# A four-layer block on one core: delta rule with its rates apart, a triangular inversion by columns on two engines, weights loaded a stage earlier, attention's tiles in another order

## The chip, the core and the metric

The kernel runs on one core of one Trainium2 chip. Its engines are TensorE (PE, with its weight load PEld), VectorE (DVE), ScalarE (ACT), GpSimd (POOL) and SyncE (SP, which here only issues DMAs); sixteen DMA engines move data. The metric is the device time of one launch in microseconds, lower is better.

## What is computed

The reference takes x of [4, 512, 256] in float32 and adds four layer-normalised branches, one after the other:

```
x = x + ln(delta_rule(ln(x)));  x = x + ln(mixture_of_experts(ln(x)))
x = x + ln(causal_attention(ln(x)));  x = x + ln(gated_ffn_with_2_of_4(ln(x)))

# delta rule, 16 heads of 16, rate beta = sigmoid(x Wb) for each token and head:
S = S + k (beta (v - S^T k))^T ;  o = S^T q
```

The experts are 64 with the 6 best taken for each token, and one shared. Attention has 16 heads of 16 with rotary positions. The feed-forward layer keeps two of each four values.

## The kernel before

The kernel is written phase by phase. Each phase has a block with a program for each engine, and each block ends in a barrier of all engines, SP among them, then a clearing of semaphores and a second barrier (`give_back`, L115). So no engine begins a phase before every engine, SP too, has reached the end of its program in the phase before. The 2048 tokens are 16 tiles of 128.

The delta rule is done in chunks of C = 16 tokens: 32 chunks for each of 4 sequences and 16 heads. `phase_delta_project` (L257) makes q, k, v and beta; `kvb` holds k, v, beta and a pad column for each token and head, KVW = 34 floats. `phase_delta_layout` (L355) normalises k and q (L394, L398 on VectorE), turns them on TensorE (L417), copies k back into `kvb` on GpSimd (L437), and SP writes `kvb` to DRAM in four DMAs (L444). `phase_delta_scores` (L465) has SP issue 64 DMAs that read it back to `mkv` with tokens of a chunk on partitions (L484), while TensorE makes the scores of the 32 chunks (L529) and VectorE takes them with a mask (L505, L507). Then VectorE waits for all 64 and multiplies `att` by beta, which came with them (L513). `phase_delta_invert` (L536) turns the 256 matrices of 16 by 16 of each partition group, so that a partition holds 16 whole matrices, and inverts them on VectorE: for each row i a product over all earlier rows (L614) and a sum over its innermost axis (L617). Then TensorE turns the result back (L579) and VectorE multiplies it by beta (L622). `phase_delta_wy` (L626), `phase_delta_chain` (L715) and `phase_delta_out` (L813) follow.

Each later phase that needs weights issues their DMA at its own start, and TensorE waits for it before its first instruction (L278, L838, L998, L1535, L1713, L1933). `phase_update` (L214) adds a branch to x between phases and issues no DMA. `phase_attention` (L1656) walks the 16 query tiles in `order` (L1687): for each sequence its tiles t = 3, 2, 1, 0. A tile's steps are 4, one for each group of 4 heads; its scores, exponents and values span t + 1 blocks of 128 keys, in three stages of a software pipeline that run 0, 2 and 4 steps late. VectorE finds the maxima of a step (L1735, L1742), and the scores of the next step wait for them (L1810). `phase_ffn` is L1900.

## Time and profile before

| | us |
|---|---|
| median of the three runs | 1691.95 (1691.03 to 1692.84) |
| the profiled execution | 1705.32 |
| its span in the trace | 1703.6 |
| TensorE busy | 1266.4 (74%) |
| VectorE busy | 900.2 (53%) |
| ScalarE busy | 567.1 (33%) |
| GpSimd busy | 608.1 (36%) |

The page gives, in this order, the busy time of each engine, forty slices of the span, the DMA queues, the chain that ended last, and the costliest groups of instructions with what they waited for. The shares are means over stages with very different limits, so the table by windows is the better view: it gives the busy time of each engine in a stretch, TensorE's granted clock as a share of 2.4 GHz (0.50 is 1.2 GHz), and the DMA engines' share.

### The profile page before, as it was taken

The page shows a single profiled execution, that of the slowest core. Times are in us where ns is not written, and L with a number is a line of the kernel's source. Part 1 is how long each engine was busy: PE and PEld are TensorE (multiplying, and loading weights), DVE is VectorE, ACT ScalarE, POOL GpSimd, SP SyncE. Part 2 cuts the span into 40 slices and gives each one's busy share as a digit, 9 for nine tenths or more (in the row PEclk, how much of TensorE's full clock was granted, in tenths as well). Part 3 has the DMA queues.
Part 4 walks back from the last instruction along what each step waited for, and adds up shares of the span by engine and source line. Part 5 has one row for each costly group of instructions (what it writes and reads, how often), then busy time and mean ns, then how long its engine had stood idle before and what let it go on. Part 6 is the DMA issues. An engine that isn't in the chain of part 4 may idle for free. (4 is left out here: it accounts for less than half of the span.)

```text
span 1703.6 us, 50838 instructions
## 1 busy us (share of the span) xinstructions
PE 1266.4 (74%) x17045; PEld 900.3 (53%) x17046; DVE 900.2 (53%) x3040; ACT 567.1 (33%) x1477; POOL 608.1 (36%) x668
## 2 busy tenths in 40 slices
PE   4755105887544839999999992496999999289994
PEld 2445104775332317777777771264666756156663
DVE  3464595645889004454444444644455544366664
ACT  3521001433431103333333330342443435333333
POOL 0010101364137735666666662451111111134443
PEclk9955555998756959999999996695988969599997
DMA  2079700000013769999998666000000000100001
GB/s 79 0 127 65 130 0 3 0 1 6 1 59 133 255 207 277 241 230 236 231 233 197 108 101 172 20 1 7 2 1 2 2 1 2 74 1 0 0 0 49
DMA packets 120954, 138.70 MB, mean 81 GB/s; under 512 B 43680, under 2 KB 105504, under 8 KB 120608
## 3 DMA queue, kind: packets, MB, share of 16 engines
q1 hardware_dynamic: 67920, 78.75, 19.2%
q0 software_dynamic: 27648, 34.21, 12.1%
q10 hardware_dynamic: 25296, 24.59, 4.9%
q8 instruction: 51, 0.84, 0.2%
q14 instruction: 39, 0.32, 0.1%
HBM read 140.88 MB, written 56.38 MB: 116 GB/s over the span
## 5 line engine op out<-in xcount | busy, mean ns | idle before, releaser
L1319 POOL DMA_INDIRECT sum_dram<-ex_y,ex_idx x160 | 249.2, 1558 | 162.0 <-DVE ex_y L1438 105.5
L1379 PE MATMUL ex_p_gv<-ex_w,ex_xt 128*128 x640 | 217.3, 462 | 0.0
L1390 PE MATMUL ex_p_y<-ex_w,ex_ht 128*128 x640 | 164.1, 379 | 0.0
L1433 DVE TENSOR_TENSOR ex_h<-ex_sg,ex_p_gv 128x176 f32<-128x176 f32 x160 | 54.1, 338 | 183.6 <-ACT ex_sg L1412 183.6
L1390 PEld LDWEIGHTS ex_p_y<-ex_w,ex_ht 128*128 128x128 f32 x640 | 121.4, 190 | 41.6
L1770 ACT ACTIVATE at_pt<-at_p_r 128x1024 f32<-128x1024 f32 (+3 forms) x128 | 90.0, 704 | 133.2 <-PE at_p_r L1846 127.7
L1723 POOL TENSOR_SCALAR_AFFINE_SELECT at_pt<-at_pt 128x512 f32<-128x512 f32 x64 | 40.8, 637 | 252.6 <-ACT at_pt L1770 252.6
L1379 PEld LDWEIGHTS ex_p_gv<-ex_w,ex_xt 128*128 128x128 f32 x640 | 109.9, 192 | 34.5 <-issue 0.9
L1846 PE MATMUL at_p_r<-at_q,ad_kt 32*128 32x128 f32 x1280 | 123.6, 330 | 3.2 <-DVE ad_qa L1742 3.0
L1735 DVE TENSOR_REDUCE at_off<-at_p_r 128x2 f32<-128x768 f32 (+2 forms) x96 | 66.1, 689 | 97.5 <-PE at_p_r L1815 97.2
L1846 PEld LDWEIGHTS at_p_r<-at_q,ad_kt 32*128 32x128 f32 x1280 | 97.6, 220 | 28.8 <-issue 17.7
L1149 POOL DMA_INDIRECT xs_dram<-ro_rows,ro_posu x96 | 93.7, 976 | 49.2 <-issue 27.5
L1417 ACT ACTIVATE ex_ht<-ex_p_h 128x256 f32<-128x256 f32 x160 | 61.5, 384 | 124.6 <-PE ex_p_h L1356 124.6
L1412 ACT ACTIVATE ex_sg<-ex_p_gv 128x176 f32<-128x176 f32 x160 | 50.8, 318 | 116.7 <-PE ex_p_gv L1379 116.7
L1438 DVE TENSOR_SCALAR ex_y<-ex_p_y,ex_score 128x256 f32<-128x256 f32 x160 | 77.3, 483 | 17.0 <-PE ex_p_y L1390 11.0
L1815 PE MATMUL at_p_r<-ad_kt,ad_qt 32*128 32x384 f32 (+3 forms) x512 | 71.0, 579 | 16.7 <-DVE ad_qa L1742 9.9
L1362 PE MATMUL ex_p_x<-cst,ex_xs 128*128 128x128 f32 x320 | 61.9, 276 | 28.7 <-DMA ex_xs<-xs_dram 28.7
L1407 ACT ACTIVATE ex_xt<-ex_p_x 128x256 f32<-128x256 f32 x160 | 60.4, 378 | 29.9 <-issue 29.0
L461 POOL TENSOR_TENSOR dw_tbd<-att,cst 128x256 f32<-128x256 f32 x32 | 24.1, 755 | 118.0 <-PEq L690 72.7
L1995 POOL TENSOR_TENSOR ff_ef<-ff_cm 128x512 bf16<-128x512 bf16 x16 | 18.4, 1152 | 123.5 <-DVE ff_cm L1967 123.5
L2069 PE MATMUL ff_p_g<-ff_wgu,ff_xt 128*128 128x512 f32 x128 | 62.3, 610 | 0.0
L1742 DVE CUSTOM_DVE_ANT_0 at_junk<-at_p_r,cst,at_off 128x128 bf16<-128x128 f32 x192 | 59.8, 349 | 3.4
(264 smaller groups left out, 2677.0 us busy)
## 6 DMA issues: line engine op xcount, KB each, us to landing
ex_w<-in_w_x SPq DMA_DIRECT2D x160, 608.0 KB
ex_xs<-xs_dram ACTq DMA_DIRECT2D x160, 134.5 KB, 4.0
xs_dram<-zeros SPq DMA_DIRECT2D x65, 134.5 KB, 3.1
kvb_dram<-kvb SPq DMA_DIRECT2D x4, 1088.0 KB
mkv<-kvb_dram SPq DMA_DIRECT2D x64, 68.0 KB
sum_dram<-zeros SPq DMA_DIRECT2D x8, 538.0 KB, 5.2
cb_more<-sum_dram SPq DMA_DIRECT2D x8, 512.0 KB
sum_dram<-ex_y,ex_idx POOLq DMA_INDIRECT x160
```

Source lines behind the costliest of these rows:

```text
L1149: pool.indirect_dma_start(xs_dram, bass.IndirectOffsetOnAxis(posu[:, n, k:k + 1], 0), rows[:, n, :], None).then_inc(sent, 16)
L1319: pool.indirect_dma_start(sum_dram[k % NS], bass.IndirectOffsetOnAxis(idx[k % YB][:, 0:1], 0), y[k % YB][:, :], None, compute_op=ALU.add). ...
L1362: last = pe.transpose(p_x[k % 2][:, c * P:(c + 1) * P], xs[:, k % NB, c * P:(c + 1) * P], st.c("ident"))
L1379: last = pe.matmul(p_gv[k % 2][:, 0:2 * FE], xt[:, k % 2, c, :], w_[:, ds(w, 1), c * 2 * FE:(c + 1) * 2 * FE].rearrange("p o f -> p (o f)" ...
L1390: last = pe.matmul(p_y[k % 2][:, 0:D], ht[:, k % 2, c, :], w_[:, ds(w, 1), own].rearrange("p o f -> p (o f)"), start=c == 0, stop=c == KF - 1)
L1417: act.activation(ht[:, k % 2], p_h[k % 2][:, 0:KF * P].rearrange("p (c t) -> p c t", c=KF), ACT.Copy).then_inc(ht_ok, 1)
L1438: dve.tensor_scalar(y[k][:, :], p_y[k % 2][:, 0:D], score[:, k, :], None, ALU.mult).then_inc(y_ok, 1)
L1735: dve.tensor_reduce(off[:, k % 2, 2 * half:2 * half + 2], bank[:, :, 0:t * P], AX.X, ALU.max).then_inc(off_ok, 1)
L1770: act.activation(pt[:, i % PB, 2 * half:2 * half + 2, 0:(t + 1) * P], turned_bank(i, half)[:, :, 0:(t + 1) * P], ACT.Exp).then_inc(exp_ok, 1)
L1815: last = pe.matmul(score_bank(i, half)[:, j, 0:(t + 1) * P], ad.qt[own, m, n * P:(n + 1) * P], ad.kt[own, m, b * L:b * L + (t + 1) * P], s ...
L1846: last = pe.matmul(bank[:, j, c * P:(c + 1) * P], ad.kt[own, m, lo:lo + P], q1[own, i % QB, :], start=True, stop=True)
L2069: last = pe.matmul(bank[:, :], xt[:, u, c, :], wgu[:, c, m, j * 512:(j + 1) * 512], start=c == 0, stop=c == KD - 1)
```

## The change

- `KVW` is 32: beta is no longer in `kvb`. It has a tile of its own, [128, 16, 16]. In the layout phase GpSimd spreads it over a tile `bx` for each of the 16 token tiles (one operation of 128x256), TensorE turns it with the constant `heads` (two multiplications of 8 columns), and ScalarE writes `rates`, once with plus and once with minus sign, at the end.
- The 64 DMAs back to `mkv` are issued by SP at the end of the layout phase, behind the write to DRAM. Only ScalarE waits for them, at the start of `phase_delta_wy`. The scores phase multiplies by minus beta in place of the mask; L513 and its wait go.
- The inversion goes by columns: for each column m it multiplies by row m and adds to all rows below, both as operations of two operands. Eleven of a partition's sixteen matrices are VectorE's, five are GpSimd's. TensorE turns back four rows at a time, as soon as both engines have them.
- Weights are loaded one phase earlier: by SP in the load phase, the chain phase, and the three update phases.
- Attention's `order` is t = 3 of all four sequences, then t = 2, 1, 0; 64 multiplications in bf16 of 128x128 stand ahead of it on TensorE, and the weight `wo` is waited for at its first use. The feed-forward phase waits for its two weights at first use.
- `y` is one buffer for the whole kernel.

The diff, cut to its core:

```diff
-KVW = 2 * DH + 2
+KVW = 2 * DH
...
+    def load(self, sp):
+        whole = self.tile[tuple(slice(None) for _ in self.tile.shape)]
+        sp.dma_start(whole, self.source).then_inc(self.ld, 16)
...
+def phase_load(nc, st, x_in, cst_in, wall):
...
+            wall.load(sp)
...
+        @block.sync
+        def _(sp):
+            for w in ahead:
+                w.load(sp)
...
-        @block.sync
-        def _(sp):
-            sp.dma_start(wall[:, :, :], w_in).then_inc(w_ld, 16)
-            sp.wait_ge(w_ld, 16)
-
         @block.vector
         def _(dve):
-            dve.memset(kvb[:, :, :, KVW - 1:KVW], 0.0).then_inc(pad_ok, 1)
             dve.memset(zeros[:, :], 0.0).then_inc(pad_ok, 1)
...
+            pe.sem_inc(bt_ps, 2)
             with pe.Fori(0, TB) as tb:
                 for b in range(B):
                     n, u = tb * B + b, b % 2
+                    pe.wait_ge(bx_ok, n + 1)
+                    for hg in range(HG):
+                        last = pe.matmul(p_b[:, b * HG + hg, ds(tb * CT, CT)], bx[:, u, hg * HP:(hg + 1) * HP, :],
+                                         st.c("heads"), start=True, stop=True)
+                    last.then_inc(bt_ps, 1)
...
+            act.wait_ge(bt_ps, NT + 2)
+            for k, sign in enumerate((1.0, -1.0)):
+                act.activation(rates[:, k].rearrange("p (c g) -> p c g", g=G), p_b[:, :, :].rearrange("p g c -> p c g"),
+                               ACT.Copy, scale=sign * DH ** 0.5).then_inc(rate_ok, 1)
...
+                    pool.wait_ge(bt_ps, n + 1)
+                    pool.tensor_tensor(bx[:, u], beta[:, ds(t, 1), :].rearrange("p o h -> p (o h)").unsqueeze(2)
+                                       .to_broadcast([P, H, C]),
+                                       st.c("eye16").unsqueeze(1).to_broadcast([P, H, C]), ALU.mult).then_inc(bx_ok, 1)
...
             sp.wait_ge(st_d, 16 * TB)
+            back = kvb_dram.rearrange("(b c j) (g h) w -> h j c b g w", b=B, j=C, g=HG)
+            for h in range(HP):
+                for b in range(B):
+                    for hg in range(HG):
+                        sp.dma_start(mkv[h * C:(h + 1) * C, :, b * HG + hg, C:C + KVW],
+                                     back[h, :, :, b, hg, :]).then_inc(mkv_ld, 16)
...
-        @block.sync
-        def _(sp):
-            rows = kvb_dram.rearrange("(b c j) (g h) w -> h j c b g w", b=B, j=C, g=HG)
-            for h in range(HP):
-                for b in range(B):
-                    for hg in range(HG):
-                        sp.dma_start(mkv[h * C:(h + 1) * C, :, b * HG + hg, C:C + KVW],
-                                     rows[h, :, :, b, hg, :]).then_inc(ld_d, 16)
-            sp.wait_ge(ld_d, 16 * HP * G)
...
-                                  st.c("mask_a").unsqueeze(1).to_broadcast([P, G, C]), ALU.mult).then_inc(a_out, 1)
+                                  rates[:, 1, ds(G * n, G)].unsqueeze(2).to_broadcast([P, G, C]),
+                                  ALU.mult).then_inc(a_out, 1)
...
-            dve.wait_ge(a_out, NC_)
-            dve.wait_ge(ld_d, 16 * HP * G)
-            dve.tensor_tensor(att[:, :, :].rearrange("p j (c g) -> p j c g", g=G),
-                              att[:, :, :].rearrange("p j (c g) -> p j c g", g=G),
-                              mkv[:, :, :, C + 2 * DH].unsqueeze(1).to_broadcast([P, C, NC_, G]),
-                              ALU.mult).then_inc(scaled, 1)
...
+    DV = HC - 5
...
-            pe.wait_ge(rows, C - 1)
             pe.wait_ge(one, C)
-            for half in range(2):
-                pe.wait_ge(out_a, (half + 1) * NB // 2)
-                pe.wait_ge(out_v, (half + 1) * NB // 2)
-                for ib in range(NB):
+            pe.wait_ge(out_a, NB)
+            pe.wait_ge(out_v, NB)
+            for ib in range(NB):
+                pe.wait_ge(rows, ib * JB + JB - 1)
+                pe.wait_ge(pool_rows, ib * JB + JB - 1)
+                for half in range(2):
                     for i in range(JB):
                         last = pe.transpose(bank[half * NB + ib][:, i, :],
                                             tt[:, ib * JB + i, half * HP:(half + 1) * HP, :], st.c("ident"))
                     last.then_inc(back, 1)
+
+        def eliminate(eng, hc, products, rows):
+            for m in range(C - 1):
+                below = C - 1 - m
+                terms = prod[:, hc, 0:below, 0:m + 1]
+                shape = [P, hc.stop - hc.start, below, m + 1]
+                if m > 0:
+                    eng.wait_ge(rows, m)
+                eng.tensor_tensor(terms, au[:, hc, m + 1:C, m].unsqueeze(3).to_broadcast(shape),
+                                  tt[:, m, hc, 0:m + 1].unsqueeze(2).to_broadcast(shape), ALU.mult).then_inc(products, 1)
+                eng.wait_ge(products, m + 1)
+                rest = tt[:, m + 1:C, hc, 0:m + 1].rearrange("p i h j -> p h i j")
+                eng.tensor_tensor(rest, rest, terms, ALU.add).then_inc(rows, 1)
...
+            pool.wait_ge(out_a, NB)
+            pool.wait_ge(out_v, NB)
+            pool.wait_ge(one, C)
+            eliminate(pool, slice(DV, HC), pool_products, pool_rows)
...
-            for i in range(1, C):
-                terms = prod[:, :, 0:i, 0:i]
-                if i > 1:
-                    dve.wait_ge(rows, i - 1)
-                dve.tensor_tensor(terms, au[:, :, i, 0:i].unsqueeze(2).to_broadcast([P, HC, i, i]),
-                                  tt[:, 0:i, :, 0:i].rearrange("p m h j -> p h j m"), ALU.mult).then_inc(products, 1)
-                dve.wait_ge(products, i)
-                dve.tensor_reduce(tt[:, i, :, 0:i], terms, AX.X, ALU.add).then_inc(rows, 1)
+            eliminate(dve, slice(0, DV), products, rows)
             for n in range(2 * NB):
-                half, ib = n // NB, n % NB
+                ib, half = n // 2, n % 2
                 dve.wait_ge(back, n + 1)
-                beta = mkv[:, :, :, C + 2 * DH].rearrange("p c g -> p (c g)")[:, half * P:(half + 1) * P]
-                dve.tensor_tensor(att[:, ib * JB:(ib + 1) * JB, half * P:(half + 1) * P], bank[n][:, :, :],
-                                  beta.unsqueeze(1).to_broadcast([P, JB, P]), ALU.mult).then_inc(b_out, 1)
-
-
-def phase_delta_wy(nc, st, kqt, mkv, att, xt):
+                dve.tensor_tensor(att[:, ib * JB:(ib + 1) * JB, half * P:(half + 1) * P], bank[half * NB + ib][:, :, :],
+                                  rates[:, 0, half * P:(half + 1) * P].unsqueeze(1).to_broadcast([P, JB, P]),
+                                  ALU.mult).then_inc(b_out, 1)
...
+            act.wait_ge(mkv_ld, 16 * HP * G)
...
-            pe.wait_ge(w_ld, 32)
+            pe.wait_ge(wo.ld, 16)
...
+    WARM = 64
...
-        order = [b * TB + t for b in range(B) for t in reversed(range(TB))]
+        order = [b * TB + t for t in reversed(range(TB)) for b in range(B)]
...
-            pe.wait_ge(w_ld, 16)
+            for _ in range(WARM):
+                pe.matmul(p_m[:, 0:P], st.cb[:, 0, :], st.cb[:, 2, :], start=True, stop=True)
...
+                    if n == 0:
+                        pe.wait_ge(wo.ld, 16)
...
+                pe.wait_ge(wgu.ld, 16)
...
+                pe.wait_ge(wd.ld, 16)
...
+        y = sb(ctx, "y", [P, NT, D])
```

## Rows read from the trace of the kernel before

**Rows 1.** Table by windows of the delta rule's stages: us, busy of each engine, clock, DMA.

```profile
113.50:155.60 42.10, 34.34 (x2048) 32.61 (x2048) 26.78 (x96) 13.23 (x32) 0.00 (x0) 0.50 1.53 65
184.40:193.00 8.60, 0.00 (x0) 0.01 (x1) 7.84 (x1) 0.00 (x0) 0.02 (x1) 0.50 0.00 0
199.40:259.50 60.10, 0.00 (x0) 0.00 (x0) 59.09 (x30) 0.00 (x0) 0.00 (x0) 0.53 0.12 45
259.50:269.80 10.30, 6.08 (x32) 5.84 (x32) 8.23 (x8) 0.00 (x0) 0.00 (x0) 0.67 0.00 0
```

**Rows 2.** Timeline of SyncE's DMA issues: start us, length us, issues (xcount).

```profile
113.51 4.73 SPq L484 DMA_DIRECT2D mkv<-kvb_dram  x7
113.51 65.44 SPq L484 DMA_DIRECT2D mkv<-kvb_dram  x64
```

**Rows 3.** Timeline of the end of the layout stage, [idle before <-releaser] at the end.

```profile
107.21 0.62 DVE L394 TENSOR_TENSOR dl_kq<-kvb,norms 128x256 f32 x1
...
108.01 0.42 POOL L437 COPY kvb<-dl_kq 128x256 f32 x1 [0.45 <-DVE dl_kq L394]
...
109.62 0.45 ACT L375 ACTIVATE kqt<-dl_p_t 128x128 f32 x2 [0.43 <-PE dl_p_t L417]
```

**Rows 4.** Timeline of two stretches in which VectorE and GpSimd work on SBUF.

```profile
272.32 0.76 POOL L461 TENSOR_TENSOR dw_tbd<-att,cst 128x256 f32<-128x256 f32 x1 [0.79 <-PE dw_p_w L699]
272.41 0.95 DVE L461 TENSOR_TENSOR dw_wkd<-dw_wc,cst 128x256 f32<-128x256 f32 x1 [3.49 <-ACT dw_wc L663]
...
340.64 0.43 DVE L461 TENSOR_TENSOR dw_wkd<-dw_wc,cst 128x256 f32<-128x256 f32 x1 [0.39 <-ACT dw_wc L663]
```

**Rows 5.** Groups of instructions by line: busy us, mean ns, idle before.

```profile
L614 DVE TENSOR_TENSOR di_prod<-di_au,di_tt 128x16 f32<-128x16 f32 (+14 forms) x15 | 36.1, 2407 | 0.6
L617 DVE TENSOR_REDUCE di_tt<-di_prod 128x16 f32<-128x16 f32 (+14 forms) x15 | 23.0, 1532 | 0.5
L461 POOL TENSOR_TENSOR dc_km<-mkv,cst 128x256 f32<-128x256 f32 x32 | 19.9, 621 | 23.5 <-PE dc_p_r L809 17.4 <-PEq L791 6.1
L1577 POOL TENSOR_TENSOR ap_ka<-ap_rc,ap_rs 128x128 f32<-128x128 f32 x16 | 8.3, 516 | 0.0
```

**Rows 6.** Timeline of five starts of stages, with what was waited for.

```profile
22.06 1.12 PE L313 MATMUL dp_p_t<-cst,dp_xn 128*128 128x128 f32 x4 [22.06 <-DMA w_qkvb<-in_w_dp]
...
413.28 3.78 PE L904 MATMUL do_p_ms<-do_sq,cst 128*128 128x512 f32 x4 [4.41 <-DMA do_onw<-in_onw]
...
1159.03 2.09 PE L1815 MATMUL at_p_r<-ad_kt,ad_qt 32*128 32x512 f32 x8 [6.80 <-DMA at_wo<-in_wo_a]
...
1475.69 0.73 DVE L1950 TENSOR_SCALAR ff_xn<-x_res,mean_var,rstd 128x256 f32<-128x256 f32 x2
1485.41 0.66 PE L2060 MATMUL ff_p_t<-cst,ff_xn 128*128 128x128 f32 x2 [28.19 <-DMA ff_wd<-in_w_down]
```

**Rows 7.** Timeline of attention's copy at_o, one for each tile, ScalarE.

```profile
1251.53 0.60 ACT L1779 ACTIVATE at_o<-at_p_o 128x512 f32<-128x512 f32 x1 [1.93 <-PE at_p_o L1857]
1271.10 0.60 ACT L1779 ACTIVATE at_o<-at_p_o 128x512 f32<-128x512 f32 x1 [1.51 <-PE at_p_o L1857]
1286.49 0.60 ACT L1779 ACTIVATE at_o<-at_p_o 128x512 f32<-128x512 f32 x1 [1.08 <-PE at_p_o L1857]
1298.48 0.60 ACT L1779 ACTIVATE at_o<-at_p_o 128x512 f32<-128x512 f32 x1 [0.65 <-PE at_p_o L1857]
1318.64 0.60 ACT L1779 ACTIVATE at_o<-at_p_o 128x512 f32<-128x512 f32 x1 [2.25 <-PE at_p_o L1857]
```

**Rows 8.** Table by windows of attention, columns as in rows 1.

```profile
1158.00:1198.00 40.00, 32.88 (x257) 21.45 (x260) 18.08 (x61) 10.43 (x14) 2.03 (x4) 0.50 0.02 6
1302.00:1326.00 24.00, 22.19 (x177) 13.72 (x177) 13.82 (x47) 7.09 (x13) 2.55 (x4) 0.64 0.01 2
```

**Rows 9.** Timeline of two multiplications in bf16 in the routing stage.

```profile
517.80 0.21 PE L1176 MATMUL ro_p_r<-ro_cum,cst_bf 128*128 128x64 bf16 x1 [0.94 <-DVE ro_prod L1069]
517.83 0.24 PE L1178 MATMUL ro_p_r<-ro_sel,cst_bf 128*128 128x64 bf16 x1
```

More of the change, by code:

```diff
@@ L107, in c, with __init__ @@
         return self.cst[:, _C[name][0]:_C[name][1]]
+class Weights:
+    def __init__(self, nc, ctx, name, shape, source):
+        self.tile = ctx.enter_context(nc.sbuf_tensor(f"w_{name}", shape, F32))
+        self.ld = ctx.enter_context(nc.semaphore(f"w_{name}_loaded"))
+        self.source = source
+    def load(self, sp):
+        whole = self.tile[tuple(slice(None) for _ in self.tile.shape)]
+        sp.dma_start(whole, self.source).then_inc(self.ld, 16)
 def opener(nc, ctx, phase):
@@ L352, in _, with phase_delta_layout @@
             pipeline(act, NT, 2, (0, take_xt), (1, take))
-def phase_delta_layout(nc, st, qr, kvb, norms, kqt, kvb_dram):
+def phase_delta_layout(nc, st, qr, kvb, beta, norms, kqt, kvb_dram, mkv, rates, mkv_ld):
     with ExitStack() as ctx:
@@ L533, in _, with phase_delta_invert @@
             pipeline(pe, NC_, 2, (0, scores))
-def phase_delta_invert(nc, st, mkv, att, zeros, xs_dram, sum_dram, zero_sem):
+def phase_delta_invert(nc, st, rates, att, zeros, xs_dram, sum_dram, zero_sem):
     JB = 4
@@ L712, in _, with phase_delta_chain @@
             pipeline(pe, NC_, 4, (0, w_part), (1, x_part))
-def phase_delta_chain(nc, st, mkv, xt, ot):
+def phase_delta_chain(nc, st, mkv, xt, ot, ahead):
     N = 2 * DH + C
@@ L739, in phase_delta_chain, with _ @@
         block = ctx.enter_context(nc.Block())
+        @block.sync
+        def _(sp):
+            for w in ahead:
+                w.load(sp)
         @block.gpsimd
@@ L1154, in _ @@
         def _(pe):
[L1155 removed]
+            pe.wait_ge(wr.ld, 16)
             def transposes(n, u):
@@ L1168, in logits @@
                 for c in range(KD):
-                    last = pe.matmul(p_l[u % 2][:, 0:NE], xt[:, u % 2, c, :], wr[:, c, :], start=c == 0, stop=c == KD - 1)
+                    last = pe.matmul(p_l[u % 2][:, 0:NE], xt[:, u % 2, c, :], wr.tile[:, c, :], start=c == 0, stop=c == KD - 1)
                 last.then_inc(l_ps, 1)
@@ L1895, in _, with phase_ffn @@
                     for g in range(HG):
-                        last = pe.matmul(p_m[:, 0:D], on[:, g, :], wo[:, g, :], start=g == 0, stop=g == HG - 1)
+                        last = pe.matmul(p_m[:, 0:D], on[:, g, :], wo.tile[:, g, :], start=g == 0, stop=g == HG - 1)
                     last.then_inc(y_ps, 1)
-def phase_ffn(nc, st, wgu_in, wd_in, y):
+def phase_ffn(nc, st, wgu, wd, y):
     FQ = FF // 4
@@ L2171, in build @@
-        y = sb(ctx, "y", [P, NT, D])
         with ExitStack() as attention:
             ad = AttentionData(nc, attention)
-            phase_attention_project(nc, st, ad, w_at)
-            phase_attention(nc, st, ad, wo_a, y)
-        phase_update(nc, st, y, "up3")
-        phase_ffn(nc, st, w_gu, w_down, y)
+            wo = Weights(nc, attention, "attention_out", [P, HG, D], wo_a)
+            with ExitStack() as project:
+                wqkv = Weights(nc, project, "attention", [P, KD, 3 * D], w_at)
+                phase_update(nc, st, y, "up2", (wqkv, wo))
+                phase_attention_project(nc, st, ad, wqkv)
```

140 lines of the change are left out of this document (59 added, 81 removed).

## The prediction

> **What bounds the kernel now.** Nearly every stage waits for the one before it (a barrier of all engines ends each), so I read the kernel as a sum of stages: first the forty slices, then the table by windows for each stretch that the diff touches, then the timeline at the ends of those stretches, and the waits for what was late. Five things are to be seen. The scores stage takes 42.1 us from 113.5, then all engines stand still until 184.4 for the DMAs back to `mkv`, then one VectorE operation of 7.84 us and a barrier fill the 8.6 us to 193.0 [rows 1]. SP issues those 64 DMAs without a pause for 65.44 us; the first seven took 4.73 us, so what sets the later 1.0 us each is how fast the DMA engines empty the queue [rows 2]. The inversion is 60.1 us of VectorE alone [rows 1]. Five stages begin with a wait for a weight, the longest 10 us [rows 6]. Attention is TensorE at two clocks [rows 7, 8].
>
> **The reload to mkv, moved.** Before, its issue ran beside the scores. Now SP issues it in the layout block, and the barrier at that block's end wants SP too: the scores can't start until the last of 64 is issued. Layout's compute ends at 110.1 [rows 3]; SP's first issue, behind the write to DRAM, began at 113.5 [rows 2]. At the old pace the last issue ends 65.4 us later, and with 0.9 us of barrier the scores begin at about 179.8. They take 42.1, the 28.8 us of standing still and the 8.6 with L513 go, and 0.9 of barrier leads to 222.8 where 193.0 was: +29.8. What hides this issue before is the scores stage itself; that cover is given up, while the landing of the last DMAs (6.4 us behind the last issue) becomes hidden. Each row is now 128 bytes, not 136; in proportion the 65.4 would be 61.6. I take half of that, since nothing says that the pace goes by bytes: +28. Bounds: 4.73 / 7 = 0.68 us each for all 64 gives 43.3 us and +7.7; the old pace gives +29.8 [rows 1, 2].
>
> A page speaks to that pace: the Trainium skill, "DMA: Bandwidth & Descriptors", section "How a descriptor splits into AXI transactions", says that a descriptor that doesn't start at a multiple of 256 bytes also fetches the bytes below its start. Rows of 136 bytes start anywhere and often cross such a boundary, rows of 128 never cross; by that rule the pace could rise by much more than the bytes fall.
>
> **Beta through TensorE.** GpSimd gets one operation of 128x256 with two SBUF inputs for each of 16 tiles. GpSimd did this shape in 0.62 to 0.76 us [rows 4, 5]. It has the time, but not beside VectorE: where GpSimd ran one for 0.76 us from 272.32, VectorE's operation of the same kind, begun at 272.41, took 0.95 and ended 0.28 behind GpSimd's end; without GpSimd it took 0.43 [rows 4]. So one waits for the other. In the layout loop VectorE's multiplication is on the path, and it already takes 0.62 beside a GpSimd copy of 0.42 [rows 3]. I take 0.5 us for each pair of tiles from that and 0.25 from two more small multiplications on TensorE: 8 x 0.75 = +6, bounds 0 and 8 x 1.5 = +12. The two ScalarE copies at the end lie under SP's issue: 0. All of this stands ahead of SP's issue, so it counts in full.
>
> **Inversion by columns.** Elements of one operation are matrices x (15 - m)(m + 1); summed over m that is 680 for each matrix, against 1240 by rows. VectorE before: 36.1 us for products, 23.0 for sums of 16 x 1240 = 19840 elements, 1.8 and 1.2 ns each [rows 5]. Now VectorE has 2 x 11 x 680 = 14960 elements. Innermost reads are of neighbours, unlike the old product, so I take 1.2 ns: 18 us, plus 30 starts of 0.16 (0.43 less 256 elements at 1.04 ns) = 4.7; alone 22.7. GpSimd has 2 x 5 x 680 = 6800 elements: between (621 ns for 256) 2.4 and (516 for 128, in short rows) 4.0 ns [rows 5], starts included; I take 2.6, 17.7 us. If the two ran side by side the longer would count: 23 to 27 us. But all these operations read two SBUF operands, and rows 4 show that such a pair goes one after the other with only the start (0.15) overlapped. Each engine has 30 operations in a chain, so they alternate: 18 + 17.7 = 36 us (28 to 45). Against 60.1: -24. On VectorE alone the same work would be 10880 x 2 x 1.2 + 4.7 = 31 us, so the five matrices on GpSimd gain nothing by this reading. The turning back: three quarters of it now lie inside the elimination, and VectorE's eight operations, 8.23 us on rates 200 bytes apart [rows 1], should take 0.69 each (8 x 0.69 = 5.5) from dense ones: 10.3 becomes 6.4, -3.9.
>
> The rule behind this is in the Trainium skill, "SBUF — State Buffer", section "Who interferes with whom": a VectorE instruction with two SBUF inputs contends with a GpSimd instruction that reads SBUF, and the later one waits. It speaks against the split; the pair in rows 4 agrees.
>
> **Weights a stage earlier.** The project stage begins at 22.06 behind its weight; normalised x is there some 1.8 us before: -1.8. The output stage waits 2 us beyond ScalarE's first square: -2. Routing -0.4. Feed-forward: TensorE begins at 1485.41, its input is there at 1475.69 + 0.41 = 1476.1: -9.2 [rows 6]. The new issues, 0.3 to 0.4 us each, are SP's in phases where SP has nothing else, and the loads (3 MB at most) have 13 us of update phase to land in: 0. In the attention projection the first input was late anyway: 0. Scores' and `wy`'s own work doesn't change.
>
> **Attention.** (a) `wo` isn't waited for: 1159.03 becomes about 1156.2. In its place stand 64 bf16 multiplications of 128x128. Two of 128x64 start 0.03 apart [rows 9]; twice the width 0.06, at half the clock 0.12: 64 x 0.09 = 6, bounds 2 and 18. Net +3. (b) The order. Copies `at_o` are one tile apart: 19.57, 15.39, 11.99 and 20.16 us for four steps each [rows 7]. The first three have stages of mean length 3.5, 2.5 and 1.5 blocks, so a step costs 4.89, 3.85, 3.00 us; by a line through them 5.4, 4.4, 3.4 and 2.6 for 4, 3, 2, 1 blocks. The fourth has long scores over short values: mean 2.5, yet 5.04 a step, as TensorE waits for VectorE's maxima, and there its clock falls to a mean of 0.64 [rows 8]. The new order puts equal lengths together: 16 x (5.4 + 4.4 + 3.4 + 2.6) = 253 us against 4 x 67.1 = 268, and some 10 us of slow stretches in the middle have no cause left: -25. (c) The first 40 us run at 0.50 [rows 8]. The multiplications ahead may lift the clock, but then come two steps in which TensorE mostly waits for maxima, as it did where the clock fell before; I expect low clock as before, and now it falls on steps of full length, two steps at 9 us in place of 5.3: +8. Sum: 3 - 25 + 8 = -14, bounds +10 (the short tiles at the end go slow as well) and -28 (all of it at full clock).
>
> **The sum.** 28 + 6 - 24 - 3.9 - 1.8 - 2 - 0.4 - 9.2 - 14 = -21.3. The profiled execution took 1705.3 us (span 1703.6), 13.4 over the median of the runs; taken off that it is 1684.0, and off the median of 1691.95 it is 1670.7, which is the forecast.
>
> **The rivals.**
> - *The reload drains faster* since its rows are aligned. For: they are the only small packets of the kernel, and each takes far longer than its bytes explain (64 x 512 packets on 16 engines in 65.4 us is 32 ns for 136 bytes). Against: no row with aligned small packets. At 0.68 us each: 1650. The page named above is the reason to give it a fifth.
> - *The engines share SBUF without waiting*: elimination 24, 12 us less: 1659. Rows 4 speak against it.
> - *Attention stays at full clock* from its first step: 14 us less: 1657. Against it is the fall in rows 8 at 92% busy.
> - *Slower than before*: attention's tiles of four blocks stay at low clock. Place: steps 2 to 18. Price: TensorE's work of a step, about 5 us, doubles, so 4 us for each step beyond the two counted; before, low clock lasted 40 us with TensorE almost full. It decides from seven more slow steps (28 us); with ten, 1711.
> - *The reload is hidden all the same* (the block's end doesn't hold the others for SP): 65 us less, 1605. At 110.1 all engines but SP were done, and they waited until 113.5 for SP [rows 2, 3].
>
> **Chances.** Forecast 0.5, fast drain 0.2, no contention 0.08, full clock 0.1, slower 0.1, hidden 0.02. The range takes in fast drain and the bounds of elimination and attention: 1640 to 1697. A measurement of this kernel can tell about 0.2% (3.4 us) from no change: faster 0.84, within it 0.05, slower 0.11.
>
> **What would show it.** SP's 64 issues end at about 183 and scores begin behind them; a scores window of 42 us; elimination of 36 us in which VectorE's and GpSimd's operations interleave and each lasts longer than alone; copies `at_o` 21 us apart for the second and third tile; the first window of attention at 0.50; TensorE in the feed-forward stage within 1 us of its first input. The forecast fails by the reload's pace first, then by attention's clock, then by GpSimd's cost for short rows.

## The result and the profile after

| | us | runs |
|---|---|---|
| before, same chip | 1692.17 median (1691.03 to 1692.84) | 4 |
| after | 1641.18 median (1639.35 to 1643.58) | 4 |
| ratio | 0.970, 95% interval 0.9683 to 0.9717 | |
| profiled execution after | 1641.08, span 1639.4, mean clock 0.86 | |

The kernel is 51.0 us faster, where 21.3 were forecast: the direction held, the size was 2.4 times as large, and the time stands at the lower edge of the range. The two profiled executions differ by 64.6 us up to the last stage's last VectorE operation (1691.0 and 1626.4), since that of before was 13 us over its own median; the run `b0_before` below shows where.

The stages, by the starts of the first or last operation of each in the timelines of both profiles:

| step | before | after | difference | forecast |
|---|---|---|---|---|
| start to layout's first multiplication | 80.4 | 79.2 | -1.2 | -1.8 |
| layout (to its last copy to kqt) | 29.4 | 36.8 | +7.4 | +6 |
| reload and scores (to the inversion's first transpose) | 83.2 | 98.3 | +15.1 | +28 |
| inversion, ahead of the elimination | 6.4 | 7.8 | +1.4 | 0 |
| elimination, turning back, start of `wy` | 71.6 | 38.0 | -33.6 | -27.9 |
| `wy`, chain, output, first update | 202.4 | 197.8 | -4.6 | -2 |
| routing, experts, combine, second update | 612.6 | 613.9 | +1.3 | -0.4 |
| attention projection and attention | 366.7 | 326.3 | -40.4 | -14 |
| third update to the feed-forward's first multiplication | 32.7 | 22.1 | -10.6 | -9.2 |
| feed-forward | 205.6 | 206.2 | +0.6 | 0 |

Table by windows of the changed kernel, columns as in [rows 1]: SyncE's issue with all engines idle, scores, elimination, turning back.

```profile
118.00:174.40 56.40, 0.00 (x0) 0.00 (x0) 0.03 (x1) 0.00 (x0) 0.00 (x0) 0.50 1.57 72
174.40:213.00 38.60, 29.59 (x2048) 27.34 (x2048) 27.09 (x96) 13.23 (x32) 0.00 (x0) 0.68 0.10 5
222.00:253.80 31.80, 5.86 (x25) 4.78 (x26) 30.74 (x31) 0.00 (x0) 29.23 (x30) 0.53 0.17 66
253.80:259.00 5.20, 1.90 (x8) 1.50 (x8) 4.37 (x8) 0.00 (x0) 0.00 (x0) 0.50 0.00 0
```

Timelines of the changed kernel: the 64 reload issues [rows 2], the pair in the layout loop with TensorE's work behind it [rows 3], the longest step of the elimination, and the feed-forward's start [rows 6].

```profile
118.28 55.03 SPq L481 DMA_DIRECT2D mkv<-kvb_dram  x64
...
112.78 0.79 POOL L462 TENSOR_TENSOR dl_bx<-beta,cst 128x256 f32<-128x256 f32 x1
113.02 0.84 DVE L413 TENSOR_TENSOR dl_kq<-q_raw,norms 128x256 f32 x1
...
113.72 1.02 PE L430 MATMUL dl_p_b<-cst,dl_bx 128*128 128x8 f32 x4
...
114.59 1.09 PE L438 MATMUL dl_p_t<-cst,dl_kq 128*128 128x128 f32 x4
...
236.15 1.42 DVE L613 TENSOR_TENSOR di_prod<-di_au,di_tt 128x704 f32<-128x704 f32 x1
236.90 1.32 POOL L613 TENSOR_TENSOR di_prod<-di_au,di_tt 128x320 f32<-128x320 f32 x1
...
1419.72 0.74 DVE L1957 TENSOR_SCALAR ff_xn<-x_res,mean_var,rstd 128x256 f32<-128x256 f32 x2
1420.18 0.69 PE L2065 MATMUL ff_p_t<-cst,ff_xn 128*128 128x128 f32 x2 [18.93 <-DVE ff_xn L1957]
```

The reader is to see four things. The 56.4 us in which only the DMA engines work are the price of the reload in the layout block, as forecast in kind. A round of the layout loop (two token tiles, eight rounds in all) takes 4.50 us where it took 3.59, which makes the 7.4 us. Its VectorE multiplication, started 0.24 behind GpSimd's, takes 0.84 for its usual 0.42, but it ends at 113.86, and TensorE's transposes of its result begin only at 114.59: ahead of them stand the small multiplications with beta, from 113.72. So it is these, 0.87 us of each round, that lengthen the path, and not VectorE's wait. In the elimination both engines are busy for 31.8 us, and neither is fast. The feed-forward's first multiplication stands 0.46 behind its input's start, not 9.7.

Attention, table by windows, from its first multiplication: the first 50 us and the rest, of the kernel before and then of the changed one (columns as in [rows 1]); behind them the timeline of four copies `at_o` of the changed one, one for each tile [rows 7].

```profile
1159.00:1209.00 50.00, 43.83 (x434) 29.80 (x434) 24.62 (x90) 15.72 (x24) 3.82 (x6) 0.59 0.01 2
1209.00:1444.70 235.70, 227.20 (x2808) 152.29 (x2807) 126.43 (x560) 102.99 (x209) 35.68 (x56) 0.88 0.01 2
1444.70:1452.70 8.00, 7.23 (x50) 4.11 (x50) 1.11 (x3) 2.80 (x8) 1.27 (x2) 0.55 0.01 2
```

```profile
1147.50:1197.50 50.00, 43.72 (x585) 29.35 (x583) 32.46 (x103) 20.15 (x28) 5.07 (x8) 0.86 0.01 2
1197.50:1390.10 192.60, 190.42 (x2639) 130.16 (x2635) 117.75 (x540) 97.00 (x199) 33.63 (x53) 1.00 0.01 2
```

```profile
1183.12 0.60 ACT L1792 ACTIVATE at_o<-at_p_o 128x512 f32<-128x512 f32 x1 [0.95 <-PE at_p_o L1871]
1203.32 0.60 ACT L1792 ACTIVATE at_o<-at_p_o 128x512 f32<-128x512 f32 x1 [1.73 <-PE at_p_o L1871]
1223.51 0.60 ACT L1792 ACTIVATE at_o<-at_p_o 128x512 f32<-128x512 f32 x1 [1.73 <-PE at_p_o L1871]
1242.41 0.60 ACT L1792 ACTIVATE at_o<-at_p_o 128x512 f32<-128x512 f32 x1 [1.51 <-PE at_p_o L1871]
```

The mean granted clock c of a window says how long the clock stood at its lower level, 1.2 GHz: 2 x (1 - c) of the window. Before that is 41 + 57 + 7 = 105 us of attention, after it is 14; the shares have two digits, so such a sum is good to some 2 us. Half of it, 52 us before and 7 after, is the most that can be lost at half the clock: where TensorE waits for another engine, less is lost.

### The profile page after: what moved, and what is told of

Same layout as the page of the kernel before. It is cut to its first block and busy times, and to the rows that moved or that the text cites. A ratio compares the mean times of both kernels' runs of the same rounds, so it can differ in the third digit from the quotient of the medians.

```text
span 1639.4 us, 51223 instructions
## 1 busy us (share of the span) xinstructions
PE 1241.5 (76%) x17173; PEld 892.9 (54%) x17174; DVE 863.3 (53%) x3038; ACT 567.6 (35%) x1479; POOL 648.0 (40%) x714
## 5 line engine op out<-in xcount | busy, mean ns | idle before, releaser
L1783 ACT ACTIVATE at_pt<-at_p_r 128x1024 f32<-128x1024 f32 (+3 forms) x128 | 89.9, 703 | 98.3 <-PE at_p_r L1860 92.5
L1860 PE MATMUL at_p_r<-at_q,ad_kt 32*128 32x128 f32 x1280 | 107.4, 295 | 0.2 <-ACT at_pt L1783 0.2
L1442 ACT ACTIVATE ex_ht<-ex_p_h 128x256 f32<-128x256 f32 x160 | 61.3, 383 | 124.4 <-PE ex_p_h L1381 122.0
L1860 PEld LDWEIGHTS at_p_r<-at_q,ad_kt 32*128 32x128 f32 x1280 | 83.4, 190 | 22.3 <-issue 14.8
L549 PE MATMUL ds_p_s<-ds_kq,ds_kbd 32*32 32x32 f32 x2048 | 29.6, 220 | 67.3 <-ACT ds_kq L517 62.9
L549 PEld LDWEIGHTS ds_p_s<-ds_kq,ds_kbd 32*32 32x32 f32 x2048 | 27.3, 133 | 69.8 <-issue 69.1
L2075 PE MATMUL ff_p_g<-w_gate_up,ff_xt 128*128 128x512 f32 x128 | 62.7, 614 | 0.0
L1829 PE MATMUL at_p_r<-ad_kt,ad_qt 32*128 32x512 f32 (+3 forms) x512 | 56.8, 501 | 6.4 <-DVE ad_qa L1755 6.1
```

Source lines behind the costliest of these rows:

```text
L1442: act.activation(ht[:, k % 2], p_h[k % 2][:, 0:KF * P].rearrange("p (c t) -> p c t", c=KF), ACT.Copy).then_inc(ht_ok, 1)
L1783: act.activation(pt[:, i % PB, 2 * half:2 * half + 2, 0:(t + 1) * P], turned_bank(i, half)[:, :, 0:(t + 1) * P], ACT.Exp).then_inc(exp_ok, 1)
L1860: last = pe.matmul(bank[:, j, c * P:(c + 1) * P], ad.kt[own, m, lo:lo + P], q1[own, i % QB, :], start=True, stop=True)
L2075: last = pe.matmul(bank[:, :], xt[:, u, c, :], wgu.tile[:, c, m, j * 512:(j + 1) * 512], start=c == 0, stop=c == KD - 1)
```

## The experiments

| kernel | median us | runs | before beside it | ratio, 95% interval | attention us | at low clock, us |
|---|---|---|---|---|---|---|
| after (first measurement) | 1641.2 | 4 | 1692.2 | 0.970 (0.9683 to 0.9717) | 250.6 | 14 |
| a0, after again | 1640.8 | 4 | 1694.6 | 0.9656 (0.958 to 0.9731) | 251.3 | 14 |
| b0, before again | 1694.2 | 1 | 1694.6 | | 283.5 | 77 |
| a3, no warm-up | 1642.2 | 4 | 1705.8 | 0.9646 (0.9577 to 0.9715) | 251.8 | 20 |
| a4, old order | 1660.9 | 4 | 1705.8 | 0.9757 (0.9702 to 0.9813) | 271.0 | 47 |
| a7, neither | 1681.2 | 4 | 1694.6 | 0.9899 (0.9823 to 0.9975) | 293.8 | 105 |
| a8, first two tiles old, no warm-up | 1644.4 | 4 | 1692.0 | 0.9716 (0.9653 to 0.9779) | 259.2 | 37 |
| a1, elimination on VectorE | 1640.7 | 4 | 1705.8 | 0.9623 (0.9566 to 0.9681) | 250.7 | |
| a5, reload beside scores | 1604.3 | 4 | 1705.8 | 0.9423 (0.9369 to 0.9476) | 250.6 | |
| c1, both of these | 1583.6 | 4 | 1692.0 | 0.9343 (0.9293 to 0.9393) | 252.0 | |

Six more were run once each: a2 1632.7, a6 1642.0, b2 1693.8, d1 1654.2, d2 1644.6 and d3 1654.2 us.

Attention is the stretch from its first multiplication to its last transpose of `at_o`; low clock is worked out from the windows as above. Single executions of the kernel before lay between 1685.8 and 1717.8 us beside these runs, the changed one's between 1636.2 and 1646.4, so kernels are compared by their stages too; the stages and the low clock are each from one profiled execution.

### Attention: order or warm-up

`a3_warm0` (base: the changed kernel, as for all but b0 and b2):

```diff
-    WARM = 64
+    WARM = 0
```

> The changed kernel without the 64 bf16 multiplications ahead of attention. Theory warm-up (they are why attention now reaches 1.00 at about 1167 and not 40 us in): attention's first windows stay at 0.50 for some 40 us again, about 20 us more of low clock at half speed, 5 us saved at the start: 5 to 12 us slower. Rival (the order of the tiles is the reason, two long tiles now stand first): the clock rises where it does now, and the kernel is some 5 us faster.

Measured: 1642.2 us, ratio 0.9646 (0.9577 to 0.9715). Low clock rose from 14 to 20 us, attention by 1.2, and its first multiplication came 0.8 us behind the projection's last operation where it came 5.8 behind. Neither theory: with the new order the 64 multiplications are paid and give nothing that these times can tell.

`a4_old_order`:

```diff
-        order = [b * TB + t for t in reversed(range(TB)) for b in range(B)]
+        order = [b * TB + t for b in range(B) for t in reversed(range(TB))]
```

> The changed kernel with attention's old order of tiles (each batch from its longest tile to its shortest), the 64 multiplications kept. Theory (each turn from a short tile to the next batch's long one lowers the clock): three stretches of 0.50 to 0.70 come back near the turns, 7 to 14 us each, and the kernel is 15 to 30 us slower; the first 20 us are as now. Rival (most of attention's gain is the warmer start): slower by under 8 us, of which equal stage lengths are the reason, with the clock at 1.00 at the turns.

`a7_warm0_old` has both edits.

> The changed kernel with both edits of attention undone: old order, no multiplications ahead. With the old order alone undone attention took 271.0 us, with the warm-up alone undone 251.8 (5 us saved ahead of it), with neither 250.6; the kernel before took 293.7. Theory (the warm-up matters with the old order, where the second tile is short): attention takes about 290 and the first 40 us are at 0.50, so 15 to 20 us slower than with the warm-up. Rival (the first stretch of the profiled execution before was a chance of that execution): about 271 to 275, and the first stretch at 0.50 is no longer than some 20 us.

Windows of a3, a4 and a7, first 50 us of attention and the rest:

```profile
1147.00:1197.00 50.00, 43.84 (x551) 29.06 (x551) 31.58 (x102) 20.12 (x28) 4.61 (x8) 0.80 0.01 2
1197.00:1390.80 193.80, 191.59 (x2671) 130.92 (x2667) 118.67 (x542) 97.06 (x200) 34.09 (x54) 1.00 0.01 2
```

```profile
1143.50:1193.50 50.00, 43.60 (x590) 30.01 (x588) 30.38 (x118) 20.52 (x33) 5.71 (x9) 0.86 0.01 2
1193.50:1406.50 213.00, 203.73 (x2658) 136.31 (x2654) 120.64 (x533) 98.00 (x200) 33.60 (x53) 0.94 0.01 2
```

```profile
1145.80:1195.80 50.00, 43.82 (x433) 29.82 (x434) 24.61 (x90) 15.71 (x24) 3.82 (x6) 0.59 0.00 1
1195.80:1431.60 235.80, 227.27 (x2810) 152.35 (x2809) 126.35 (x560) 103.09 (x209) 35.69 (x56) 0.88 0.01 2
```

Undoing the order costs 19.7 us (1660.9 against 1641.2), undoing both 40: for a7 the theory held in each number (293.8 us, 41 us low at the start, 20.3 us over a4). The two edits are not a sum. With the old order the warm-up is worth 20 us, with the new one nothing.

How much of this is clock can be read from the copies `at_o`, since most tiles lie wholly at the upper level. Of a4, from its start; then the first one of a7:

```profile
1177.78 0.60 ACT L1792 ACTIVATE at_o<-at_p_o 128x512 f32<-128x512 f32 x1 [0.92 <-PE at_p_o L1871]
...
1205.17 0.60 ACT L1792 ACTIVATE at_o<-at_p_o 128x512 f32<-128x512 f32 x1 [0.66 <-PE at_p_o L1871]
1221.08 0.60 ACT L1792 ACTIVATE at_o<-at_p_o 128x512 f32<-128x512 f32 x1 [1.07 <-PE at_p_o L1871]
1240.64 0.60 ACT L1792 ACTIVATE at_o<-at_p_o 128x512 f32<-128x512 f32 x1 [1.51 <-PE at_p_o L1871]
...
1268.03 0.60 ACT L1792 ACTIVATE at_o<-at_p_o 128x512 f32<-128x512 f32 x1 [0.66 <-PE at_p_o L1871]
1288.53 0.60 ACT L1792 ACTIVATE at_o<-at_p_o 128x512 f32<-128x512 f32 x1 [2.02 <-PE at_p_o L1871]
```

```profile
1190.44 0.60 ACT L1792 ACTIVATE at_o<-at_p_o 128x512 f32<-128x512 f32 x1 [0.92 <-PE at_p_o L1871]
```

The tile at a turn takes 15.91 us at the upper level (1205.17 to 1221.08) and 20.50 when the clock falls (1268.03 to 1288.53). With every tile of a4 compared in this way with its like at the upper level, the low clock behind the start costs 12.6 us; in a7 it is 25, in b0 15. From attention's first multiplication to the first copy it is 34.3 us in a4 and 44.6 in a7, so the longer low stretch at the start costs 10.3. Of the 20.4 us between a4 and the changed kernel's attention, 8 are then left for the order itself; at the upper level one tile of each length takes 62.9 us together in the old order (15.9, 19.6, 15.4 and 12.0) and 60.4 in the new one (20.2, 16.8, 13.5 and 9.8). Of the 33 us between b0 and the changed kernel, 25 are clock and 8 are order.

`b0_before` is the kernel before, unchanged.

> The kernel before once more, for its profile. Its profiled execution took 13.4 us over the median of its other runs. Theory (that excess lies in attention's clock): attention takes 275 to 285 us here where it took 293.7, and every other stage agrees within 1 to 2 us. Rival (it lies in the delta rule's stages at low clock, scores or wy): attention takes 293 again.

1694.2 us; attention took 283.5, and from its end to the feed-forward's last operation the stages agree within 1.4 us. Of the 13.4 us that the first profiled execution lay over its median, attention was 10.2. I had taken them off the total, but had read attention's cost from that execution.

`a0_after_again`:

> The changed kernel once more, beside the kernels of this call. Nothing is left out. The first measurement was 1641.2 us with attention's pass from first multiplication to last in 250.6. Theory (the clock at the start of attention is the same in each execution of this order): within 3 us of 250.6 again. Rival (it depends on the moment at which a fall meets the clock's steps): attention longer by 10 us or more, with a first stretch of 40 us at 0.50 as before.

1640.8 us, ratio 0.9656 (0.958 to 0.9731), attention 251.3, 14 us low: the new order's clock repeats.

`a8_first_two_old`:

```diff
-    WARM = 64
+    WARM = 0
+        order = [3, 2] + [n for n in order if n not in (3, 2)]
```

> The changed kernel without the 64 multiplications, in a mixed order: the first two tiles as in the old order (four blocks, then three of the same batch), the rest by length as in the new one. Old order without them took 293.8 us for attention, new order without them 251.8. Theory A (the second tile decides how long the first low stretch lasts): 40 us at 0.50 at the start and none later, attention 265 to 272. Theory B (the first stretch goes by chance or by what came before): no more than 22 us at 0.50 and attention at about 252.

1644.4 us, ratio 0.9716 (0.9653 to 0.9779). The first low stretch was 33 us of the first 50 (clock 0.67; a3 had 20, a7 41), attention 259.2. The second tile accounts for about 13 of the 21 us of low clock between a3 and a7 at the start. Attention's time lies between the two theories: under the 265 to 272 of A, over the 252 of B.

`d1_vector_pause`:

```diff
             for k in range(STEPS):
+                if k == 28:
+                    for part in range(6):
+                        if part > 1:
+                            dve.wait_ge(paused, part - 1)
+                        dve.memset(pause[:, part % 2, :], 0.0).then_inc(paused, 1)
```

> The changed kernel with one pause put into VectorE's stream in the middle of attention: ahead of the maxima of step 28 (the last tile but one of four blocks or the first of three, clock at 1.00 for some 70 us by then) it clears a scratch tile six times, about 1.2 us each, so TensorE has to wait some 4 to 6 us for the maxima. In the new order TensorE is busy 9.8 of every 10 us and the clock stays at 1.00; at the turns of the old order it is busy 7.9 of 10, waiting for VectorE, and 0.50 follows for 10 to 20 us. Theory (waiting for VectorE is what lowers the clock): 0.50 for 10 us or more behind the pause and attention of 250.6 + 5 + at least 5 = 261 or more. Rival (it is the short blocks, or the length of the kernel so far, not the wait): the clock stays at 1.00, attention 253 to 257.

Windows of a turn of the old order in b0 (the next long tile's scores begin at about 1231):

```profile
1229.00:1232.00 3.00, 3.00 (x42) 1.82 (x42) 1.27 (x9) 1.78 (x5) 0.46 (x1) 1.00 0.00 0
1232.00:1235.00 3.00, 2.68 (x27) 1.31 (x21) 2.63 (x7) 0.96 (x4) 0.67 (x2) 1.00 0.02 5
1235.00:1238.00 3.00, 2.23 (x22) 0.91 (x21) 2.33 (x10) 0.52 (x2) 0.60 (x1) 1.00 0.00 0
1238.00:1241.00 3.00, 1.95 (x14) 0.81 (x14) 1.81 (x9) 0.77 (x3) 0.63 (x1) 0.90 0.00 0
1241.00:1244.00 3.00, 3.00 (x28) 1.99 (x24) 2.38 (x6) 0.00 (x0) 0.00 (x0) 0.50 0.00 0
...
1250.00:1253.00 3.00, 3.00 (x41) 1.98 (x39) 2.33 (x6) 1.48 (x2) 0.00 (x0) 0.89 0.02 5
```

and of the pause in d1:

```profile
1281.00:1284.00 3.00, 2.77 (x45) 1.71 (x45) 2.46 (x3) 1.25 (x2) 0.64 (x1) 1.00 0.00 0
1284.00:1287.00 3.00, 0.00 (x0) 0.00 (x0) 2.46 (x3) 0.54 (x2) 0.00 (x0) 0.68 0.00 0
1287.00:1290.00 3.00, 0.00 (x0) 0.00 (x0) 2.75 (x4) 0.00 (x0) 0.00 (x0) 0.50 0.00 0
1290.00:1293.00 3.00, 2.48 (x16) 2.07 (x16) 1.70 (x9) 0.78 (x1) 0.00 (x0) 0.50 0.02 5
1293.00:1296.00 3.00, 3.00 (x36) 1.55 (x36) 1.80 (x6) 0.03 (x1) 0.64 (x1) 0.61 0.00 0
1296.00:1299.00 3.00, 2.96 (x35) 1.93 (x33) 1.43 (x7) 2.06 (x4) 0.22 (x1) 1.00 0.00 0
```

In b0 TensorE's busy time falls from 3.00 to 1.95 of 3 us while VectorE works on the long tile's maxima; then the clock is at 0.50, though TensorE is busy again. In d1 a wait for VectorE in the middle of the new order brings the clock down as well, so a wait of 6.8 us is enough. Attention took 259.5 us, under the 261 of the theory: 6.8 us without work and about 2 of slow work, since the clock was back 5 us after TensorE was. In both cases the lower level lasted 10.2 us. In d1 it began 1.3 us into the pause, so half of it fell on idle time; in b0 it began behind the last of four waits of 0.3 to 0.7 us each, so all of it fell on work.

That the short waits of a turn are what lowers the clock is not shown by this. In a4 the same four waits (0.3, 0.5, 0.7 and 0.7 us) left the clock at 1.00 at the first turn, and it fell behind them at the second; what makes the difference is open. Open too is why the warm-up shortens the first stretch from 41 to 14 us with the old order and only from 20 to 14 with the new one.

### The elimination

`a1_all_vector` gives all 16 matrices to VectorE:

```diff
-    DV = HC - 5
+    DV = HC
-                pe.wait_ge(pool_rows, ib * JB + JB - 1)
-            eliminate(pool, slice(DV, HC), pool_products, pool_rows)
```

> The changed kernel with all sixteen matrices on VectorE, GpSimd only clearing. In the changed kernel the elimination took 31.3 us (222.07 to 253.4) with both engines at work in every step. Theory (a VectorE and a GpSimd operation on SBUF take turns, the split gains nothing): 10880 x 2 elements at 1.04 ns and 30 starts of 0.16 us give 27 us, so the kernel is some 4 us faster, and an operation on all sixteen matrices lasts as long as the present pair's 1.4 us or less. Rival (they work side by side, VectorE's own share is what takes 31.3): 16/11 of that, 45 us, the kernel 14 us slower.

`a2_gpsimd_part_out` is the same with `DV = HC - 5` kept.

> The changed kernel with GpSimd's part of the elimination left out: VectorE does its eleven matrices, the other five stay the unit matrix, so the output is not the reference's. Theory (the two engines take turns): VectorE's 2 x 7480 elements at 1.04 ns and 30 starts of 0.16 us take 20.4 us where the pair takes 31.2, and an operation of 704 elements takes 0.89 us, not 1.4. Rival (VectorE's access patterns make it slow, not GpSimd): 31 us again.

Longest product (timeline) and the elimination as a window, of a1 and then of a2:

```profile
239.61 1.23 DVE L611 TENSOR_TENSOR di_prod<-di_au,di_tt 128x1024 f32<-128x1024 f32 x1
```

```profile
226.20:255.10 28.90, 5.88 (x24) 4.71 (x24) 27.88 (x31) 0.00 (x0) 0.00 (x0) 0.57 0.22 83
```

```profile
231.49 0.89 DVE L611 TENSOR_TENSOR di_prod<-di_au,di_tt 128x704 f32<-128x704 f32 x1
```

```profile
221.40:243.10 21.70, 5.87 (x24) 4.70 (x24) 20.67 (x31) 0.00 (x0) 0.00 (x0) 0.52 0.28 108
```

VectorE's operation on eleven matrices takes 0.89 us alone and 1.42 with GpSimd at work; on all sixteen it takes 1.23. In whole: 21.7 us for the eleven alone, 28.9 for sixteen alone, 31.3 for the split. Five matrices cost 7.2 us on VectorE and 9.6 as waiting when GpSimd does them. The split loses 2.4 us. By the Trainium skill, "SBUF — State Buffer", section "Who interferes with whom", a VectorE instruction with two SBUF inputs contends with a GpSimd instruction that reads SBUF; the 0.53 us that GpSimd's 320 elements add to VectorE's 0.89 agree with that. The total of a1 (1640.7) does not show the 2.4 us: its reload took 57.7 us for 55.0.

### The reload

`a5_reload_in_scores` moves the 64 issues to a SyncE block of the scores phase; `wy` waits for them as in the changed kernel.

```diff
 (phase_delta_layout)
-                        sp.dma_start(mkv[h * C:(h + 1) * C, :, b * HG + hg, C:C + KVW],
-                                     back[h, :, :, b, hg, :]).then_inc(mkv_ld, 16)
 (phase_delta_scores)
+        @block.sync
+        def _(sp):
+            reload(sp, kvb_dram, mkv, mkv_ld, range(0, HP))
```

> The changed kernel with the 64 reloads issued by SyncE in the scores block, not in the layout block; their landing is still waited for in the wy stage. In the changed kernel SyncE issues them in 55.03 us (0.86 each) while all others stand still, and the scores follow. Theory A (the pace of 0.86 comes from rows of 128 aligned bytes): the same 55 us run beside the 38 to 42 us of scores, the inversion begins at about 174, 40 us earlier than at 214.3, and the kernel is 40 us faster. Theory B (the pace was 1.02 before because TensorE, VectorE and ScalarE worked beside it): the issue takes 65 us again, 30 us faster.

1604.3 us, ratio 0.9423 (0.9369 to 0.9476). The inversion began at 173.4. Theory A held: the 64 issues took 52.8 us beside the scores, so the engines' work beside them does not slow them, and 37 us of the changed kernel lie in the place of these issues.

Three kernels look for what sets the pace, with the kernel before as the slow end:

```diff
 (a6_rows_shifted; d2_dram_plus8 has 2 for 16)
-    kvb_dram = nc.dram_tensor("kvb_dram", (T, H, KVW), F32, kind="Internal").ap()
+    kvb_flat = nc.dram_tensor("kvb_dram", (T * H * KVW + 64,), F32, kind="Internal").ap()
+    kvb_dram = kvb_flat[16:16 + T * H * KVW].rearrange("(t h w) -> t h w", h=H, w=KVW)
 (d3_sbuf_plus8)
+                mkv = mkv_flat[:, 2:2 + NC_ * G * (C + KVW)].rearrange("p (c g w) -> p c g w", c=NC_, g=G)
 (b2_rows128_of_136, base: before)
-                        sp.dma_start(mkv[h * C:(h + 1) * C, :, b * HG + hg, C:C + KVW],
-                                     rows[h, :, :, b, hg, :]).then_inc(ld_d, 16)
+                        sp.dma_start(mkv[h * C:(h + 1) * C, :, b * HG + hg, C:C + 2 * DH],
+                                     rows[h, :, :, b, hg, 0:2 * DH]).then_inc(ld_d, 16)
```

> The changed kernel with the copy of keys and values in DRAM moved by 64 bytes, so that of the reload's rows of 128 bytes every second one lies across a multiple of 256 bytes; bytes and packets are as they are. The 64 issues took 55.03 us with unmoved rows, 65.44 with rows of 136 bytes before. Theory (where a row lies sets the pace): 60 us or more. Rival (bytes or the target's layout set it): 55 us within 2.

> The kernel before with the reload cut to the 128 bytes of keys and values in each row of 136; beta's place in mkv is filled with ones, so the output is not the reference's. The pitch of the rows in DRAM and in SBUF stays. Before, 64 issues took 65.4 and 66.2 us; with rows of 128 bytes 52.8 to 59.4; a shift by 64 bytes changed nothing (55.5). Theory A (a row length of 136 is what costs): 53 to 59 us. Theory B (the pitch of 136 in DRAM or 200 in SBUF costs): 65 us.

> The changed kernel with the copy of keys and values in DRAM moved by 8 bytes, so every row of 128 bytes starts 8 bytes behind a multiple of 128. 64 issues took 53 to 60 us in kernels with rows at multiples of 64 bytes, 63.8 to 66.2 in the three executions with a pitch of 136 bytes in DRAM (and 200 in SBUF), with row lengths of 136 and of 128. Theory A (the start in DRAM off a multiple of 64 costs): 63 us or more. Theory B (the start in SBUF costs): 53 to 60.

> The changed kernel with mkv moved by 8 bytes in SBUF, so every row of 128 bytes lands 8 bytes behind a multiple of 64. Theory A (the start in DRAM costs): 53 to 60 us for the 64 issues. Theory B (the start in SBUF costs): 63 us or more. If this and its sister both stay under 60, the pitch itself is left as the cause.

The issues of a5, a6, b2, d2, d3 in the timelines of SyncE:

```profile
119.26 52.76 SPq L499 DMA_DIRECT2D mkv<-kvb_dram  x64
```

```profile
117.06 55.45 SPq L481 DMA_DIRECT2D mkv<-kvb_dram  x64
```

```profile
114.53 63.79 SPq L484 DMA_DIRECT2D mkv<-kvb_dram  x64
```

```profile
122.01 55.61 SPq L481 DMA_DIRECT2D mkv<-kvb_dram  x64
```

```profile
118.03 67.83 SPq L481 DMA_DIRECT2D mkv<-kvb_dram  x64
```

The twelve executions whose rows start at multiples of 64 bytes within `mkv` took 51.5 to 59.5 us for the 64 issues. Four have rows off such a grid and took 63.8 to 67.8: in d3 each row starts 8 bytes off, and with the pitch of 200 bytes (before, b0 and b2) each of the eight groups has its own distance, 0, 8, 16 and so on to 56 bytes, one of them on the grid. The length of the row and its start in DRAM did not matter; d2 only paid some 4 us more in the write to DRAM, its first issue came at 122.0. So it is the start of the rows in SBUF, by a single execution of d3 that lies outside the range of the twelve; whether a grid of 32 bytes would do was not tried. The Trainium skill, "DMA: Bandwidth & Descriptors", section "How a descriptor splits into AXI transactions", says that a descriptor that does not start at a multiple of 256 bytes also fetches the bytes below its start. By that rule a shift of 64 bytes in DRAM changes what is fetched; a6's pace, 55.5 us, is that of the others, so that rule is not what decides here. What moves the pace between 51.5 and 59.5 is open.

### A version that beats both

`c1_reload_two_vector` is a1 with 40 issues in the scores block, as in a5, and 24 in the inversion block:

```diff
 (phase_delta_invert, behind the zero fills)
+            reload(sp, kvb_dram, mkv, mkv_ld, range(5, HP))
```

> A version put together from the runs so far: the changed kernel with all sixteen matrices on VectorE, and the 64 reloads issued 40 in the scores block and 24 in the inversion block behind the zero fills, waited for in wy. The reload in the scores block alone gave 1604.3 us, where SyncE's issue (52.8 us) still outlasted the scores (40.5) by 13 us; VectorE alone gave an elimination of 28.8 us for 31.2. Theory: 40 issues at 0.82 are 33 us and lie under the scores, 24 more (20 us) and the fills (11 us) under the 45 us of inversion, so 1641 - 54 - 2.4 = 1585 us. Rival (issue in the inversion block slows the fills or wy waits for the landing): 1595 or more.

1583.6 us (1581.0 to 1586.5), ratio 0.9343 (0.9293 to 0.9393): 57.6 us under the changed kernel, 1.4 from the time worked out. The 40 issues took 36.2 us beside some 40 us of scores, the 24 took 21.1 and ended at 194.5, while the inversion ended behind 202.

## Why the prediction was right or wrong, step by step

- **The reload's place.** Right: SyncE's issue holds the block's end, all others stand still for 56 us, and the landing is hidden. a5 shows the price of the place, 37 us; c1, with the issues split over two stages, 55 (57.6 less the 2.4 of the elimination).
- **The reload's size.** Mis-sized: +28 forecast, +15.1 measured. The pace was 0.86 us where 0.99 was taken (8.5 us less). I weighed only bytes and crossings of 256 bytes in DRAM; d3 shows the start in SBUF, which neither of my bounds spoke of, though the value lay between them. Another 3.5 us are scores, 38.6 for 42.1, since part of them ran at full clock (0.68 for 0.50), and 1.4 us a shorter gap between layout's last copy and the first issue. The rival "fast drain" went too far: its 0.68 was never reached.
- **Beta through TensorE.** The sum was near, +7.4 for +6, and the split was wrong, so this is luck in part. I took 0.5 us a round for VectorE's and GpSimd's waiting and 0.25 for TensorE's small multiplications. The wait is there (0.84 for 0.42), but its end lies 0.73 us ahead of the transposes that need it; the small multiplications are the 0.9 us by which a round is longer.
- **Elimination.** Right in kind, mis-sized by 5: 31.3 us where 36 was taken. That the engines wait for each other holds. VectorE's element costs 1.04 ns, not 1.2, and GpSimd's 320 elements add 0.53 us to VectorE's operation, not the 0.83 taken for them (320 x 2.6 ns). That the five matrices on GpSimd gain nothing was said, and a1 shows a loss of 2.4. For VectorE alone I had 31 us; it takes 28.9.
- **Turning back and weights.** Right: -4.9 for -3.9 from the elimination's end to `wy`'s first multiplication; the feed-forward's start -10.6 for -9.2, project -1.2 for -1.8. The output stage's wait behind ScalarE's square went (TensorE now starts 0.7 us behind it, not 2.6).
- **Attention, the step that failed.** It is "(c)": the start was to stay at low clock as before and cost +8 on longer tiles. The low stretch there was 14 us, not 40, and the shorter one is worth about 10 us (44.6 to 34.3 to the first copy), so this term was wrong by 18 us and in its sign. Either edit alone shortens the stretch, the order to 20 us (a3), the warm-up to 14 (a4); I took both for nothing because TensorE still waits for maxima in the first steps. "(a)" held, +2.4 for +3. "(b) The order" gave 15 us to equal lengths and 10 to the slow stretches; the runs give 8 and, in b0, 15, so its -25 was near -23 with the weights reversed. The line through mean lengths hid that: the fourth tile's 20.16 us were 15.9 at the upper level, so 4.3 of them were clock and not maxima, and the steps of equal length took 5.05, 4.21, 3.37 and 2.46 us, not 5.4, 4.4, 3.4 and 2.6. I also measured the low stretches too narrowly: [rows 8] are two of them, 40 and 24 us, but low clock summed over all windows of attention was 105 us. With that sum the bound of -28 would have lain beyond the -40 that the two profiles show.
- **The rival "full clock"** came near the outcome (14 us stayed low) and had a chance of 0.1, with 14 us as its price beyond the forecast; the profiles show 26, or 16 without the 10.2 of the first profile's excess. The rivals "slower" and "hidden reload" did not occur, the latter only when the issues were moved (a5, c1).
- **The profiled execution's excess.** It was taken off the total while it sat in attention (10.2 us, b0). This hid part of the miss.
